# The last two groups of edges: scatters spread otherwise, the last group in halves, the final waits on SyncE

### What is the reference?

```python
x_i = x[tgt]
x_j = x[src]
feat = jnp.concatenate([x_i, x_j - x_i], axis=-1)
h = jax.nn.relu(feat @ W1 + b1)                 # hidden: 512
msg = h @ W2 + b2                               # 256
out = jax.ops.segment_sum(msg, tgt, num_segments=num_nodes)
deg = jax.ops.segment_sum(jnp.ones((msg.shape[0], 1)), tgt, num_segments=num_nodes)
y = x + out / (deg + 1e-08)
return (y - mean(y)) / jnp.sqrt(var(y) + 1e-05) # per row
```

### Which lines change?

`rows_before` may now hand a tile to be scattered one step earlier: step 47 gets six scatters in place of four, step 48 six in place of four, and the last step eight in place of twelve, the four of group 47 in its second part and the four of group 48 in its last. SyncE, in place of GpSimd, waits for the scatters at the end. The last group is scanned in two halves of 256 columns, turned back in two halves into the other pair of banks of `l2`, and its residual, statistics, roots and scales are made in halves too.

```diff
--- before.py
+++ after.py
@@ -53,7 +53,7 @@
 def rows_before(u):
 
     evenly = GROUPS * TILES * (u - FILL_STEPS) // (LAST + 2 - FILL_STEPS)
-    return evenly if u > LAST + 1 else min(evenly, TILES * (u - 3))
+    return min(evenly, TILES * max(u - 2, 0)) if u < LAST + 2 else evenly
 
 
 def edges(s):
@@ -223,6 +223,11 @@
                 return [(b, b % SLOTS, b // SLOTS) for b in range(AHEAD, FIRST_BLOCKS)]
             return [(b, b % SLOTS, b // SLOTS) for b in range(blocks_before(u), blocks_before(u + 1))]
 
+        def row_parts(u, phase):
+
+            rows = finished_rows(u, phase)
+            return parts(rows) if u <= LAST else [[], rows[:-TILES], [], rows[-TILES:]]
+
         def parts(items):
 
             cuts = [(len(items) * c + 2) // HC for c in range(HC + 1)]
@@ -324,6 +329,8 @@
             for u in range(2, FILL_STEPS):
                 step(u, u % 2, "fill", last_fill=u == FILL_STEPS - 1)
             scatter_steps(step)
+            for slot in range(HOLD):
+                sp.wait_ge(scattered[slot], 16 * TILES * len(range(slot, GROUPS, HOLD)))
 
 
         @block.gpsimd
@@ -385,7 +392,7 @@
             def step(u, par, phase):
                 gathers = live(u + 2) and not (u < 0)
                 blocks = parts(step_blocks(u, phase))
-                rows = parts(finished_rows(u, phase))
+                rows = row_parts(u, phase)
                 if phase == "fill" and live(u):
                     add_residual(u, par)
                 if gathers:
@@ -407,8 +414,6 @@
             pool.wait_ge(tail_out, 16)
             pool.wait_ge(cols_ready, 3)
             scatter_steps(step)
-            for slot in range(HOLD):
-                pool.wait_ge(scattered[slot], 16 * TILES * len(range(slot, GROUPS, HOLD)))
 
 
         @block.scalar
@@ -470,8 +475,15 @@
                                      scale=1.0 / FEAT)\
                     .then_inc(e_root, 1)
 
+            def last_root(half):
+                act.wait_ge(e_var, LAST + half + 1)
+                tiles = slice(2 * half, 2 * half + 2)
+                nc.scalar.activation(e_std[:, 0, tiles], e_stats[:, 0, tiles, 2], ACT.Sqrt, bias=eps[:, :],
+                                     scale=1.0 / FEAT)\
+                    .then_inc(e_root, 1)
+
             def final_row(s, t):
-                act.wait_ge(e_ready, s + 1)
+                act.wait_ge(e_ready, s + 1 + (t // 2 if s == LAST else 0))
                 row = hold[:, s % HOLD, t]
                 nc.scalar.activation(row, row, ACT.Identity, bias=e_shift[:, s, t:t + 1], scale=e_rstd[:, s, t:t + 1])\
                     .then_inc(normed, 1)
@@ -506,9 +518,10 @@
             root(LAST_BLOCK)
             normalise_rows(LAST_BLOCK)
             scatter_steps(step)
-            edge_root(LAST, 0)
-            for t in range(TILES):
-                final_row(LAST, t)
+            for half in range(2):
+                last_root(half)
+                for t in range(2 * half, 2 * half + 2):
+                    final_row(LAST, t)
 
 
         @block.tensor
@@ -565,9 +578,13 @@
 
             def turn_back(s, par, half):
 
-                if half == 0:
+                if s == LAST:
+                    pe.wait_ge(summed, MC * s + MC * (half + 1))
+                elif half == 0:
                     pe.wait_ge(summed, MC * s + MC)
-                bank = l2[:, par, half].rearrange("p (t f) -> p t f", f=FEAT)
+                if s == LAST:
+                    pe.wait_ge(y_done, 2 * s)
+                bank = l2[:, 1 if s == LAST else par, half].rearrange("p (t f) -> p t f", f=FEAT)
                 for t in range(2):
                     for m in range(MC):
                         at = (2 * half + t) * P
@@ -734,12 +751,26 @@
                         0.0 if first else sums[:, m, GROUP - 1:GROUP], ALU.mult, ALU.add)\
                         .then_inc(summed, 1)
 
+            def last_sums(half):
+
+                if half == 0:
+                    dve.wait_ge(l2_done, HC * LAST + HC)
+                    dve.wait_ge(same_in[0], landed(LAST, 0, 16))
+                    wait(dve, turned_back, 2 * LAST)
+                cut = slice(half * GROUP // 2, (half + 1) * GROUP // 2)
+                before_cut = (half * GROUP // 2 - 1) % GROUP
+                for m in range(MC):
+                    dve.wait_ge(summed, MC * (LAST - 1 + half) + m + 1)
+                    nc.vector.tensor_tensor_scan(
+                        sums[:, m, cut], same[:, 0, cut], l2[:, 0, m, cut], sums[:, m, before_cut:before_cut + 1],
+                        ALU.mult, ALU.add).then_inc(summed, 1)
+
             def rows_before_norm(s, par, half):
 
                 dve.wait_ge(turned_back, 2 * s + half + 1)
                 dve.wait_ge(residual, s + 1)
                 slot = s % HOLD
-                bank = l2[:, par, half].rearrange("p (t f) -> p t f", f=FEAT)
+                bank = l2[:, 1 if s == LAST else par, half].rearrange("p (t f) -> p t f", f=FEAT)
                 for t in range(2):
                     tile = 2 * half + t
                     row = hold[:, slot, tile]
@@ -755,6 +786,20 @@
                 for t in range(0, TILES, 2):
                     last = pair_stats(e_stats[:, par, t:t + 2], rows[:, t:t + 2])
                 last.then_inc(e_var, 1)
+
+            def last_stats(half):
+                dve.wait_ge(y_done, 2 * LAST + half + 1)
+                tiles = slice(2 * half, 2 * half + 2)
+                pair_stats(e_stats[:, 0, tiles], hold[:, LAST % HOLD, tiles]).then_inc(e_var, 1)
+
+            def last_scale(half):
+                dve.wait_ge(e_root, LAST + half + 1)
+                tiles = slice(2 * half, 2 * half + 2)
+                nc.vector.reciprocal(e_rstd[:, LAST, tiles], e_std[:, 0, tiles]).then_inc(e_inv, 1)
+                dve.wait_ge(e_inv, LAST + half + 1)
+                nc.vector.scalar_tensor_tensor(out=e_shift[:, LAST, tiles], in0=e_stats[:, 0, tiles, 1], scalar=-1.0,
+                                               in1=e_rstd[:, LAST, tiles], op0=ALU.mult, op1=ALU.mult)\
+                    .then_inc(e_ready, 1)
 
             def edge_scale(s, par):
                 dve.wait_ge(e_root, s + 1)
@@ -798,8 +843,16 @@
             fill_steps(step, after_zero=finish_degrees)
             block_scale(LAST_BLOCK)
             dve.wait_ge(residual, FILL_STEPS)
-            scatter_steps(step)
-            edge_scale(LAST, 0)
+            for u in range(FILL_STEPS, LAST + 1):
+                step(u, u % 2, "scatter")
+            edge_scale(LAST - 1, 1)
+            last_sums(0)
+            last_sums(1)
+            for half in range(2):
+                rows_before_norm(LAST, 0, half)
+                last_stats(half)
+            last_scale(0)
+            last_scale(1)
 
 
 _INS = ["x", "src", "dst", "L0_gnn_W1", "L0_gnn_b1", "L0_gnn_W2", "L0_gnn_b2"]
```

### Where does the old version spend its time?

How to read it: one execution, slowest core, us unless ns; L and a number is a source line. 1 busy time by engine, 2 the same in 40 slices (tenths; PEclk the granted TensorE clock), 3 DMA queues, 4 the chain that set the end, 5 groups by cost and what they waited for, 6 DMA issues and landing times. The chain is left out here.

```text
span 1029.5 us, 14140 instructions
## 1 busy us (share of the span) xinstructions
PE 963.0 (94%) x4712; PEld 789.2 (77%) x4712; DVE 720.6 (70%) x1331; ACT 630.4 (61%) x1232; POOL 686.5 (67%) x711
## 2 busy tenths in 40 slices
PE   0489999999999999999999999999999999999990
PEld 0368888888888888887888888888888888888880
DVE  3768898898898898875666656656656656656552
ACT  2477777777778778765555555555555555555542
POOL 2575676576576576547777777777777777777624
PEclk9989999999999999999999999999999999999995
DMA  5888988899888898832222322232333333333211
GB/s 163 260 315 296 313 305 302 306 307 295 315 307 299 300 303 308 303 116 64 81 82 81 95 91 91 90 101 89 99 99 93 97 104 95 97 102 102 83 36 52
DMA packets 66161, 181.04 MB, mean 176 GB/s; under 512 B 14849, under 2 KB 22678, under 8 KB 66088
## 3 DMA queue, kind: packets, MB, share of 16 engines
q1 hardware_dynamic: 37192, 110.66, 30.3%
q0 software_dynamic: 28224, 69.34, 23.0%
q10 hardware_dynamic: 672, 0.13, 0.1%
HBM read 110.91 MB, written 76.94 MB: 182 GB/s over the span
## 5 line engine op out<-in xcount | busy, mean ns | idle before, releaser
L546 PE MATMUL l<-xt_hi,w_hi 128*128 128x512 f32 (+1 forms) x784 | 328.4, 419 | 0.5 <-DVE h_lo L721 0.4
L550 PE MATMUL l<-xt_hi,w_lo 128*128 128x512 f32 (+1 forms) x784 | 312.3, 398 | 0.0
L548 PE MATMUL l<-xt_lo,w_hi 128*128 128x512 f32 (+1 forms) x784 | 310.5, 396 | 0.0
L463 ACT ACTIVATE h_hi<-l,b_col 128x512 fp32r<-128x512 f32 x196 | 134.8, 688 | 273.5 <-PE l L550 272.8
L721 DVE TENSOR_TENSOR h_lo<-l,h_hi 128x512 fp32r<-128x512 f32 x196 | 135.2, 690 | 199.9 <-ACT l L464 199.9
L359 POOL DMA_INDIRECT xi<-in_x_dram,take x196 | 192.1, 980 | 96.4 <-issue 43.8
L366 POOL DMA_INDIRECT out_dram<-hold,put x196 | 202.2, 1032 | 80.6 <-issue 54.2
L359 POOL DMA_INDIRECT xj<-in_x_dram,take x196 | 191.0, 975 | 53.7 <-issue 46.7
L432 ACT ACTIVATE node<-node,n_shift,n_rstd 128x256 f32<-128x256 f32 x294 | 155.0, 594 | 51.7 <-DVE n_shift L659 51.7
L550 PEld LDWEIGHTS l<-xt_hi,w_lo 128*128 128x128 f32 x784 | 149.2, 190 | 35.4
L669 DVE TENSOR_TENSOR xt_lo<-turn,xt_hi 128x512 fp32r<-128x512 f32 x196 | 133.4, 681 | 56.0 <-ACT xt_hi L458 55.6
(11 more groups left out here) (62 smaller groups left out, 887.6 us busy)
## 6 DMA issues: line engine op xcount, KB each, us to landing
node<-in_x_dram SPq DMA_DIRECT2D x97, 512.0 KB, 6.0
out_dram<-node SPq DMA_DIRECT2D x97, 512.0 KB, 4.4
same<-same_dram SPq DMA_DIRECT2D x49, 128.0 KB, 3.3
xi<-in_x_dram,take POOLq DMA_INDIRECT x196, 3.3
xj<-in_x_dram,take POOLq DMA_INDIRECT x196
out_dram<-hold,put POOLq DMA_INDIRECT x196, 2.4
hold<-in_L_gnn_W_dram SPq DMA_DIRECT2D x1, 1024.0 KB, 8.6
hold<-in_L_gnn_W_dram SPq DMA_DIRECT2D x1, 512.0 KB, 10.6
```

What stands on the lines that cost most here:

```text
L463: nc.scalar.activation(h_hi[:, c], l1[:, c % 2], ACT.Relu, bias=b1_col[:, c:c + 1])
L546: nc.tensor.matmul(l1[:, c % 2, cut], w1_hi[:, k, cols], xt_hi[:, par, k, cut], start=(k == 0), stop=False)
L548: nc.tensor.matmul(l1[:, c % 2, cut], w1_hi[:, k, cols], xt_lo[:, par, k, cut], start=False, stop=False)
L550: last = nc.tensor.matmul(l1[:, c % 2, cut], w1_lo[:, k, cols], xt_hi[:, par, k, cut], start=False, stop=(k == KC - 1))
```

### What were the times without the change?

| what | before |
|---|---|
| time, median of 3 runs | 1030.44 us (1030.23 to 1032.27) |
| the profiled execution's own time | 1031.27 us |
| its span in the trace | 1029.5 us |
| busy: TensorE matmul / VectorE / ScalarE / GpSimd | 963.0 / 720.6 / 630.4 / 686.5 us |
| scatters `out_dram<-hold,put` on GpSimd | 196, 1032 ns each |
| scans on VectorE (L732) | 96, 1261 ns each |

### What did the forecast say?

TensorE was taken to bound most of the span, GpSimd the last step; 1030.4 - 1.2 (last step) - 1.4 (end) = 1027.8 us, 8 in 10 between 1025.6 and 1029.6.

### Faster or slower?

New time over old: 0.9971, so close to no change.

| | before | after |
|---|---|---|
| median (10 runs each) | 1030.34 us (1029.61 to 1032.27) | 1028.30 us (1025.68 to 1028.82) |
| span of the profiled execution | 1029.5 us | 1026.4 us |
| last matmul of layer 2 starts | 1003.09 | 1003.34 |
| ScalarE's first row of the last group starts | 1011.78 | 1011.04 |
| last scatter starts | 1017.51 | 1016.31 |

The ratio of the times is 0.9971, with a 95% interval of 0.9962 to 0.9979: some 3 us, or 2.2 to 3.9 us, less. The medians differ by 2.0 us, the means of the ten runs by 2.8, the profiled spans by 3.1. The last four lines, from the timelines and the spans (starts and stretch in us), tell where it comes from: the last scatter starts 1.2 us earlier, and the stretch behind it is 1.9 us shorter.

The account below looks back on a forecast made before the run.

Parts of the forecast that it names:

- both terms of the forecast: Last step: last scatter starts earlier, worth 1.2 us; program's end: final waits moved to SyncE, estimated at 1.4 us.
- GpSimd sets the last step: Last step: GpSimd bounds it with twelve scatters back to back, 1003.32 to 1017.51, one every 1.29 us.
- the last group's own chain: Last step: with four scatters fewer, scans to ScalarE's rows set the line; last scatter starts at 1016.3, worth 1.2 us.
- The term that was most off: Last group on VectorE: scans in halves end about 0.3 us later, but the 0.75 us wait for turn-back goes.
- the hidden root: Last group on ScalarE: first half's root hides under second half's statistics; first row begins near 1011.05 instead of 1011.78.
- ScalarE's order delays nothing: Last group: second root placed behind the first half's rows costs nothing, since GpSimd is slower.
- The step that was mis-sized: Behind the last scatter: with SyncE waiting, GpSimd can finish under the landing; estimated at 1.4 us, no row pricing it.
- The way to slower: Last group's scans: a half costs a whole one's 1.22 us, chain grows 2.1 us, time 1031.3 us; slower given 0.04.

Follow-up runs that it names:

- the kernel with the last group whole: Spread scatters and SyncE's waits added to the kernel before, without the halves; ratio 0.9981 (0.9972 to 0.9990), median 1028.55 us.

### Why was the prediction right, and where a step was off?

The main cause of the 0.9971 is that GpSimd, whose closing drain of 8.9 us ends this program, gets to its last instruction earlier. In the profiled executions the drain runs out 3.1 us earlier: 1.9 us because GpSimd no longer waits for the last scatters to land, and 1.2 us because its last scatter starts earlier. With the waits alone moved to SyncE the kernel's ratio was 0.9974 (0.9963 to 0.9986), and with all but them it was 0.9991 (0.9982 to 1.0): the times show the waits' share, and the last step's share rests on the traces.

- The time. Forecast were 1027.8 us within 1025.6 to 1029.6, and faster by over 0.2% as the likeliest outcome (0.60); measured were 1028.30 us and a ratio of 0.9971. That the median came within 0.5 us is in part luck: both terms of the forecast were set too low, 1.2 + 1.4 = 2.6 us, where the traces show 1.45 + 1.9 = 3.35, which would have made it 1027.05 us; the ten runs after lie between 1025.68 and 1028.82.
- GpSimd sets the last step, by twelve scatters in a row. This held: with the last group of edges in halves but twelve scatters still in the last step, 14.42 us passed from the last matmul to the last scatter, exactly as in the kernel before.
- With eight scatters the last group's own chain, from its scans to ScalarE's rows, takes over, and the last scatter starts near 1016.3. It started at 1016.31. In that execution TensorE was through 0.25 us later than in the one before, so that the chain's real gain is 14.42 - 12.97 = 1.45 us, where 1.2 had been summed. The term that was most off is that of the scans and of VectorE's wait behind them: the scans in halves were to cost 0.3 us and the vanished wait to give 0.75, together 0.45 us; from the first scan's start to the residual passed 2.57 us (1005.07 to 1007.64) in place of 3.20 (1004.81 to 1008.01), 0.63 less. The scans themselves took 0.21 us more (2.66 in place of 2.45). From the residual to ScalarE's first row another 0.37 us went (3.77 to 3.40), where the sum had left about 0.28 for the hidden root.
- The square root of the first half's variances on ScalarE hides under the second half's statistics, and ScalarE's order delays nothing. Both held: the root ran at 1009.27, before VectorE's last statistics at 1010.04, and the second half's rows began at 1012.74, 2.3 us before their first scatter at 1015.02.
- The step that was mis-sized is the end: 1.4 us had been set for moving the final waits to SyncE, "between nothing and the 2.4 us of the landing and somewhat more", on the ground that no row prices it. That GpSimd can finish under the landing was right. The move measured 1.9 us (12.0 to 10.1 us behind the last scatter's start, in every pair of kernels that differ in it), and a row of the kernel before bears on it: the source view of the closing line shows the drain's start at 1020.4, 1.9 us after the last scatter was done. Of the 9.6 us that were put down to GpSimd's waits and the program's end, 8.9 are this drain.
- The way to slower, a half scan as dear as a whole one, did not come: a scan of 256 columns took 0.73 us, one of 512 took 1.26.

Neither half of the rebuilt last step is worth much alone. In the traces spreading gave 0.30 us without the halves, the halves gave nothing without the spreading, and both gave 1.45: each takes away one of two limits, the row of scatters and the last group's chain, that lie within half a microsecond of each other.

### What carries over to other kernels?

Look at what stands behind the last busy record: the sequencer's instructions of the closing line tell which engine ends the program, and here the long drain counted from that engine's last instruction. In such a case the waits for the last transfers belong on an engine that has time left, so that landing and drain run side by side. Where two limits end close together, as a queue of issues and a chain of dependences did here, take both away or neither, and compare traces by distances from a common event, since TensorE's arrival differed here by up to 1 us between executions, more than spreading or halves alone are worth.

### What did the runs show of the hardware that was not expected?

GpSimd's closing drain took 8,887 ns where GpSimd had already waited for its scatters, and where it had not, in four kernels, it ended 8.9 us after the record of its last scatter did; the landing (2.4 us after issue) fell within that time and added nothing. What its length depends on was not tried.

TensorE's granted clock fell from its upper level (1.00, 2.4 GHz) to its lower one (0.50, 1.2 GHz) in the midst of the last turn-back; before it TensorE had stood idle for 3.88 us since the last matmuls of layer 2. Windows of 1 us, of the kernel with the last group whole (window, length, TensorE's busy time and instructions, granted clock, share and GB/s of DMA):

```profile
1006.00:1007.00 1.00, 0.41 (x4) 1.00 0.00 0
1007.00:1008.00 1.00, 1.00 (x7) 0.51 0.32 113
1008.00:1009.00 1.00, 0.19 (x1) 0.50 0.32 115
```

In the kernel before, the fall came in the window from 1008 to 1009 (0.55) and most of the eight transposes were through: their median was 273 ns, against 390 ns here. With it go the 0.15 us that spreading alone fell short of the 0.45 expected of it: VectorE's wait for the turn-back was 0.84 in place of 0.75 us, and its residual took 1.73 in place of 1.66. The kernel with the waits alone moved, whose last group is whole too, agrees: with the clock at 0.84 in the window from 1007 to 1008 and 0.50 in the next, the transposes' median was 417 ns, the wait 0.92 and the residual 1.73 us. In the kernel after, the clock fell as well (0.78 in the window from 1007 to 1008, 0.50 in the next), and the second half's transposes took 421 ns and more; VectorE was at the first half's residual and statistics meanwhile and did not wait for them.
